# A vision block's causal convolution: the first 128 features by halves of the images, in two banks, and a residual's bias added behind the convolution

## The diff under test

Chunk 0 goes in two halves of 16 images: the first half of its projection into bank 1, the second into bank 6, each with its own signal, its own last tap on ScalarE and its own three passes on VectorE. Chunks 1 and 2 stay whole. z, which also uses bank 1, now waits for the passes of the first half. The addition of the output bias to h moves on VectorE from ahead of the convolution to behind it.

```diff
+XZ = ((0, 0, 1), (0, 1, 6), (1, None, 7), (2, None, 0))
...
-            def own_tap(m):
-                act.wait_ge(xz_acc, m + 1)
+            def own_tap(i):
+                m, u, at = XZ[i]
+                n = slice(0, N) if u is None else slice(u * UN, (u + 1) * UN)
+                act.wait_ge(xz_acc, i + 1)
                 own = PP_CW + m * TAPS + TAPS - 1
-                nc.scalar.activation(conv[:, 1, m, :], bank[(6 + m) % 8][:], ACT.Copy,
+                nc.scalar.activation(conv[:, 1, m, n], bank[at][:, n], ACT.Copy,
                                      scale=ppt[:, own:own + 1]).then_inc(conv_in, 1)
...
             own_tap(0)
             own_tap(1)
+            own_tap(2)
             silu(0)
-            own_tap(2)
+            own_tap(3)
...
-                    ins = mm(bank[(6 + m) % 8][:, n], win[r, c, m * P:(m + 1) * P], xT_one[r, c, n], start=(c == 0),
+                    ins = mm(bank[XZ[whole][2]][:, n], win[r, c, m * P:(m + 1) * P], xT_one[r, c, n], start=(c == 0),
                              stop=(c == 1))
-                if u == U - 1:
+                if u == U - 1 or m == 0:
                     ins.then_inc(xz_acc, 1)
...
                 input_projection(2, u)
+            pe.wait_ge(conv_out, 1)
...
             layer_norm(0, h, add_b)
-            dve.wait_ge(in_rows, 16)
-            V.tensor_tensor(h[:], h[:], row[:, 1:2, :].to_broadcast([P, NT, D]), ALU.add).then_inc(hb_ready, 1)
...
-            for m in range(KI):
-                dve.wait_ge(conv_in, m + 1)
+            for i, (m, u, at) in enumerate(XZ):
+                dve.wait_ge(conv_in, i + 1)
+                n = slice(0, N) if u is None else slice(u * UN, (u + 1) * UN)
                 tap = PP_CW + m * TAPS
-                xv = bank[(6 + m) % 8][:].rearrange("p (b t) -> p b t", b=B)
-                sv = conv[:, 1, m, :].rearrange("p (b t) -> p b t", b=B)
+                xv = bank[at][:, n].rearrange("p (b t) -> p b t", t=T)
+                sv = conv[:, 1, m, n].rearrange("p (b t) -> p b t", t=T)
                 for s in range(1, TAPS):
...
                 ins.then_inc(conv_out, 1)
+            dve.wait_ge(in_rows, 16)
+            V.tensor_tensor(h[:], h[:], row[:, 1:2, :].to_broadcast([P, NT, D]), ALU.add).then_inc(hb_ready, 1)
             dve.wait_ge(xrep_ready, 1)
```

More of the change, by code:

```diff
@@ L474, in _ @@
             act.wait_ge(in_small, 48)
-            def own_tap(m):
-                act.wait_ge(xz_acc, m + 1)
+            def own_tap(i):
+                m, u, at = XZ[i]
+                n = slice(0, N) if u is None else slice(u * UN, (u + 1) * UN)
+                act.wait_ge(xz_acc, i + 1)
                 own = PP_CW + m * TAPS + TAPS - 1
-                nc.scalar.activation(conv[:, 1, m, :], bank[(6 + m) % 8][:], ACT.Copy,
+                nc.scalar.activation(conv[:, 1, m, n], bank[at][:, n], ACT.Copy,
                                      scale=ppt[:, own:own + 1]).then_inc(conv_in, 1)
             def silu(m):
-                act.wait_ge(conv_out, m + 1)
+                act.wait_ge(conv_out, m + 2)
                 nc.scalar.activation(xc[:, m, :], conv[:, 1, m, :], ACT.Silu,
@@ L490, in _ @@
             own_tap(1)
+            own_tap(2)
             silu(0)
-            own_tap(2)
-            act.wait_ge(xz_acc, KI + 1)
+            own_tap(3)
+            act.wait_ge(xz_acc, len(XZ) + 1)
             nc.scalar.activation(sz[:], bank[1][:, 0:UN], ACT.Silu, bias=spt[:, SP_Z:SP_Z + 1]).then_inc(sz_ready, 1)
@@ L646, in input_projection @@
                 n = slice(u * UN, (u + 1) * UN)
+                whole = [i for i, (of, half, _) in enumerate(XZ) if of == m and half in (u, None)][0]
                 for c in range(2):
                     r = slice(0, HALF + c)
-                    ins = mm(bank[(6 + m) % 8][:, n], win[r, c, m * P:(m + 1) * P], xT_one[r, c, n], start=(c == 0),
+                    ins = mm(bank[XZ[whole][2]][:, n], win[r, c, m * P:(m + 1) * P], xT_one[r, c, n], start=(c == 0),
                              stop=(c == 1))
-                if u == U - 1:
+                if u == U - 1 or m == 0:
                     ins.then_inc(xz_acc, 1)
```

## The program it belongs to

```python
xz = x @ W_in + b_in                      # x: the normalised tokens
xc, z = jnp.split(xz, 2, axis=-1)         # 384 features each
# 4 taps along each image's 16 tokens, every feature by itself, causal
xt = lax.conv_general_dilated(xt, conv_w, window_strides=(1,), padding=((3, 0),), ...,
                              feature_group_count=384) + conv_b
xc = silu(xt)
delta = softplus(xc @ W_dt + b_dt)[..., :8]
BC = (xc @ W_x + b_x)[..., 16:]
...                                       # a scan over the tokens gives ys
out = ssm_out * silu(z) @ W_out + b_out
h = h + out                               # h: the embedded tokens
```

## Baseline

| what | value |
|---|---|
| median of 3 runs (lowest to highest) | 128.59 us (128.5 to 133.25) |
| profiled execution, and its span | 127.94 us, 126.1 us |
| busy: PE, DVE, ACT | 117.6, 61.8, 41.4 us |
| mean granted TensorE clock | 0.985 of full speed |
| chain that ended last: PE, DVE, ACT | 74%, 17%, 3% of the span |
| the bias added to h (DVE, L1106) | 19.18 to 20.13 us, 0.95 us |
| last projection of chunk 0's second half (PE, L649) | ends at 20.55 us |

### Its profile

One profiled execution on the slowest core, in us unless ns is written; L12 is line 12 of the kernel. 1 busy time (PEld: TensorE's weight loads), 2 busy tenths in 40 slices (PEclk: granted clock), 3 DMA queues, 4 the chain that ended last, 5 costly groups with the idle time before them and its releaser, 6 DMA issues.

```text
span 126.1 us, 3113 instructions
## 1 busy us (share of the span) xinstructions
PE 117.6 (93%) x1291; PEld 92.6 (73%) x1291; DVE 61.8 (49%) x207; ACT 41.4 (33%) x104; POOL 26.1 (21%) x31
## 2 busy tenths in 40 slices
PE   6999599989999999698989999999999999999990
PEld 2799268536464887377554998989988898989880
DVE  2003936976772376829988920413610460271481
ACT  0040124555336921339045004605055005523000
POOL 0000300000299400000310587500063341030000
PEclk9999999999999999958999999999999999999999
DMA  3999889999930000004689998349001110005303
GB/s 76 373 341 317 283 292 379 414 420 459 363 139 4 5 5 5 0 0 186 162 345 418 417 405 339 138 110 185 12 31 62 37 33 31 0 31 159 96 0 125
DMA packets 11839, 22.71 MB, mean 180 GB/s; under 512 B 3089, under 2 KB 7874, under 8 KB 11794
## 3 DMA queue, kind: packets, MB, share of 16 engines
q1 hardware_dynamic: 9376, 19.40, 43.2%
q0 software_dynamic: 720, 1.75, 3.9%
q10 hardware_dynamic: 1730, 1.37, 3.8%
HBM read 19.58 MB, written 4.26 MB: 189 GB/s over the span
## 4 chain that ended last, share of the span: by engine, by line
PE 74%; DVE 17%; ACT 3%; issue 2%; POOL 1%; DVEq 0%; ACTq 0%
PE bank L975 13%; PE bank L955 8%; PE bank L595 6%; PE bank L960 5%; DVE conv L1119 5%; PE bank L628 5%; PE bank L980 3%; DVE st L1054 3%; PE bank L769 3%; PE bank L933 3%; PE bank L986 2%; PE bank L649 2%; PE bank L830 2%; PE bank L903 2%; PE bank L888 2%
## 5 line engine op out<-in xcount | busy, mean ns | idle before, releaser
L579 ACT ACTIVATE hid<-bank,ppt 128x160 f32<-128x160 f32 x48 | 14.5, 408 | 31.5 <-PE bank L960 22.8
L975 PE MATMUL bank<-pjw,hid 128*128 128x192 f32 x96 | 17.1, 329 | 0.0
L595 PE MATMUL bank<-zeros 128*128 128x512 bf16 x54 | 15.4, 422 | 1.2 <-DVE zeros L1094 1.2
L975 PEld LDWEIGHTS bank<-pjw,hid 128*128 128x128 f32 x96 | 15.4, 190 | 0.5 <-issue 0.5
L413 POOL TENSOR_TENSOR rstd<-ve,cst 128x2 f32<-128x2 f32 x6 | 4.4, 737 | 51.6 <-DVE ve L1067 33.6
L1306 DVE TENSOR_TENSOR conv<-bank,pjb 128x192 f32<-128x192 f32 x10 | 3.6, 358 | 19.2 <-PE bank L975 17.5
L448 POOL DMA_INDIRECT choice_out<-conv,put x7 | 6.7, 961 | 24.8 <-DVE conv L1306 12.6
L595 PEld LDWEIGHTS bank<-zeros 128*128 128x128 bf16 x54 | 5.2, 104 | 6.8 <-issue 2.1
L440 POOL DMA_INDIRECT slot_rows<-tokw,to_row x8 | 8.0, 1000 | 9.3 <-DVE to_row L1253 7.2
L955 PE MATMUL bank<-ssm,fcw 128*128 128x160 f32 x60 | 9.2, 303 | 0.0
L955 PEld LDWEIGHTS bank<-ssm,fcw 128*128 128x128 f32 x60 | 8.4, 190 | 0.3 <-issue 0.3
(11 more groups left out here) (166 smaller groups left out, 195.0 us busy)
## 6 DMA issues: line engine op xcount, KB each, us to landing
fcw<-in_fc_w SPq DMA_DIRECT2D x8, 768.0 KB, 9.7
pjw<-in_pj_w SPq DMA_DIRECT2D x8, 576.0 KB, 10.9
pat<-in_patches SPq DMA_DIRECT2D x6, 256.0 KB, 4.4
slot_rows<-in_empty SPq DMA_DIRECT2D x1, 1300.0 KB, 17.1
pat<-slot_rows SPq DMA_DIRECT2D x7, 130.0 KB, 2.7
choice_out<-zeros SPq DMA_DIRECT2D x1, 768.0 KB, 18.5
pjb<-in_pj_b SPq DMA_DIRECT2D x1, 768.0 KB, 3.5
pat<-choice_out SPq DMA_DIRECT2D x4, 192.0 KB, 3.0
```

The source lines that it names most:

```text
L579: nc.scalar.activation(hid[:, e % HB, f, :], bank[2 * (e % 2) + m][:, n * CAP:(n + 1) * CAP], ACT.Gelu, bias=ppt[:, PP_FCB + e * KF + f:PP ...
L595: mm(to[:], zeros_b[:, 0:P], zeros_b[:], start=True, stop=True)
L975: ins = mm(to[:, 0:D], hid[:, first_e % HB, f, 0:P], pjw[:, first_e, f, :], start=(f == 0), stop=(f == KF - 1))
```

## Forecast, written ahead of the run

VectorE's convolution passes were taken to bound the stretch, then TensorE: of 1.0 us earlier, 0.35 us hidden and 0.65 us won. 128.59 - 0.65 = 127.95 us; predicted 127.9 us, range 127.2 to 128.8.

## On the chip

Faster: a run takes 1.1% less time than it did.

The changed kernel takes 126.78 us in the median of 6 runs (126.34 to 126.87), the kernel before 128.83 us in the same comparison. The ratio is 0.9893, 95% interval 0.9853 to 0.9933. The predicted range (127.2 to 128.8 us) lies above the measured median; the ratio, applied to the 128.59 us from which the prediction started, gives 127.2 us, the range's lower edge. A second comparison, under the experiments, gave 126.80 against 128.02 us and 0.9922 (0.9885 to 0.9959). The ratio leaves out executions that took over 1.5% longer than their kernel's fastest (13 of the 53 of the kernel before in all comparisons, none of the 18 of the change); the medians include them.

What follows compares the result with a forecast made beforehand.

Steps and rivals of the forecast that it cites:

- What bounds the stretch: Convolution stage: VectorE's nine passes, 21.36 to 27.55 us, set the end; TensorE waits 0.52 us for the last silu.
- VectorE's earlier start: First half's passes start at about 19.6 us; the convolution ends at about 26.6, 1.0 us earlier, despite three added instructions.
- TensorE becomes the limit: Last state matmuls can't start before about 27.7 us, behind z and chunks 0 and 1: 0.65 us won, 0.35 hidden.
- The other side: Order of work meets TensorE's clock badly, a drop to 0.5 becoming usual: about 132 us; slower by over 2%, chance 0.07.

## Afterwards

### Why the prediction was right in its direction and wrong in its size

**What bounds the stretch: right.** VectorE's passes for the taps were to set the start of the last state matmuls; they did, and they still do in the changed kernel: TensorE waits 0.20 us there for the last silu, where it waited 0.52 us.

**VectorE's earlier start: right.** Starting on the first half was to bring the end of the convolution forward by 1.0 us although the split adds three instructions. Measured from the first projection, the passes end after 9.31 us instead of 10.29.

**"TensorE becomes the limit": wrong, and this is the step that failed.** The prediction took 0.35 of the 1.0 us as hidden, because the state matmuls of chunks 0 and 1 were one row of 3.55 us that began 0.14 us behind z, and it read the row as work without a gap. But the row held a wait. The rows of the weight loads (PEld) in the timeline of the kernel before show it:

```profile
24.29 1.49 PEld L663 LDWEIGHTS bank<-xc,wst 128*64 128x64 f32 x16 [0.59 <-ACT xc L486]
26.32 1.06 PEld L663 LDWEIGHTS bank<-xc,wst 128*64 128x64 f32 x12 [0.54 <-ACT xc L486]
28.36 1.06 PEld L663 LDWEIGHTS bank<-xc,wst 128*64 128x64 f32 x12 [0.97 <-ACT xc L486]
```

The weight loads of every chunk waited for its silu, those of the middle one for 0.54 us, which the row of PE doesn't show, as the ends of matmuls are modelled. In the changed kernel the same 28 matmuls took 3.19 us, 0.36 us less, and their weights loaded in one piece:

```profile
24.00 2.95 PEld L669 LDWEIGHTS bank<-xc,wst 128*64 128x64 f32 x28
27.61 1.06 PEld L669 LDWEIGHTS bank<-xc,wst 128*64 128x64 f32 x12 [0.66 <-ACT xc L490]
```

So nothing was hidden: all of the 0.99 us reached the state matmuls. With the last pass of the last chunk left out on top of the change, the convolution ended 0.67 us earlier and the residual's matmuls, which follow the state matmuls, started 0.40 us earlier; only then did TensorE run without a wait from the projections on. The limit that the prediction named exists, 0.40 us further on.

That 28 matmuls fit into 3.19 us has its reason in the kernel: their weights have 64 columns, and it puts the two halves of the images side by side (`tile_position=(0, u * SS)`). In the trace of the changed kernel the second of a pair starts 7 ns after the first, and the next pair 0.216 us after this one; 13 such steps and a last matmul of 0.38 us are 3.19 us. The projections, with weights of 128 columns, go singly: 20 of them stand as 4.33 us on the chain of waits of the run with one pass less, 217 ns each. The Trainium skill, page "TensorE: Matmul & The Clock Gate", section "Wait — 56ns, not 53.3ns?", has back-to-back matmuls follow each other at columns / 2.4 GHz and 2.5 ns more, which for 256 columns gives an estimate of 109 ns. This trace doesn't agree for single matmuls, which took twice that at full granted clock; the page's were bf16, and these are fp32.

**The main cause of the result** is that the last state matmuls start 0.99 us earlier behind the first projection, 10.11 us instead of 11.10, in both profiles of the changed kernel. Both parts are needed for all of it: with the halves alone, the bias ahead of the convolution as before, it was 10.59 us, and with the bias alone moved, 11.09 us. The bias ahead of the convolution keeps VectorE busy when the first half is ready, and without halves there is nothing to start on when the bias is out of the way.

**The size.** Predicted were 0.65 us and 127.9 us (128.59 - 0.65 is 127.94, where the prediction writes 127.95); the stretch gave 0.99 us, as the 0.35 us taken as hidden measured nothing. 0.99 / 128.0 would be a ratio of 0.992: the comparison of 126.80 with 128.02 us gave 0.9922, and that of 126.78 with 128.83 us, 0.9893, holds it in its interval. Where the granted clock was 0.99 or more the mean times differ by 0.99 us, and below that by 0.72 us, from 5 to 9 executions each that scatter by up to 1.7 us. Without the wrong term the forecast would have been about 127.6 us; the two ratios, applied to the same 128.59 us, give 127.6 (0.9922) and 127.2 us (0.9893), within the range of 127.2 to 128.8. So the term alone doesn't explain that the median, 126.78 us, fell under the range: the medians themselves move, and the kernel before alone gave 128.02 to 128.83 us. What the 0.4 us between 1.37 us (0.0107 x 128) and 0.99 us were in the first comparison stays open; its interval reaches from 0.9 to 1.9 us. A run of the change whose first pass was made to wait for both halves leaves some doubt too: its last state matmuls came 1.34 us later than with the change, yet its ratio was 0.9959 and not above 1.

**The other side**, a clock drop that becomes the usual case at about 132 us, did not come: the changed kernel took 126.34 to 126.87 us in six executions and 126.22 to 127.83 us in twelve.

### What to carry to other kernels

Where one engine can start only when a whole tile is there, as VectorE here, splitting the first tile can pay if the engine is free at that moment; look for what stands ahead of it in its own program, and move that behind, as far as its reader allows. Here either part alone gave 0.51 us or nothing, and both 0.99 us. Before calling another engine the next limit, look for hidden waits in its row: here a merged row of 28 matmuls (3.55 us) held one that the rows of the weight loads show (0.54 us).

### What the runs showed of the hardware

TensorE's clock fell in different places in executions of kernels that differ little. The windows of the kernel before (stretch, then its length, busy time of each engine, granted clock, DMA share, GB/s) show it in the attention:

```profile
53.00:54.00 1.00, 1.00 (x6) 0.60 (x6) 0.58 (x2) 0.81 (x4) 0.00 (x0) 1.00 0.00 0
54.00:55.00 1.00, 1.00 (x35) 0.37 (x34) 0.53 (x1) 0.24 (x1) 0.00 (x0) 0.55 0.00 0
55.00:56.00 1.00, 1.00 (x94) 1.00 (x75) 0.00 (x0) 0.00 (x0) 0.00 (x0) 0.50 0.00 0
56.00:57.00 1.00, 1.00 (x96) 1.00 (x84) 0.39 (x2) 0.78 (x4) 0.00 (x0) 0.50 0.06 16
```

0.50 is the level of 1.2 GHz, 1.00 that of 2.4 GHz; TensorE had been busy all of the microsecond before it fell. The 192 small matmuls there took 2.84 us, most of them at the lower clock, and 2.12 us at full clock in the profile of the changed kernel:

```profile
53.73 2.12 PE L837 MATMUL bank<-hid,v 32*32 32x64 f32 x192
```

In the second profile of the change the lower level stood from 42 to 45 us instead:

```profile
42.00:43.00 1.00, 1.00 (x6) 0.51 (x6) 0.79 (x2) 0.99 (x2) 0.00 (x0) 0.50 0.00 0
```

In the first profile with the halves alone it stood from 18 to 21 us, in the projections. In the second comparison six executions of the change with a mean granted clock under 0.99 took 127.32 us in the mean, the six others 126.48 us, which is 0.84 us or nearly as much as the change. In the first comparison four and two such executions were only 0.25 us apart (126.81 and 126.56 us), so what a drop costs in the whole time is not settled here.
